# Expert stage of a top-2 mixture: expert weights copied three blocks ahead instead of two, outputs in four PSUM banks instead of two

## The edit

Copies of expert weights run three blocks ahead of the block that VectorE scales, in the same ring of four slots, and the first loop is preceded by three blocks' copies. The outputs of the blocks go round four PSUM banks (2 to 5) where they went round two (2 and 3), so that `outputs(i)` waits for the scaling of block i-4 and not i-2. Banks 4 and 5 hold maxima in the attention stage and nothing in the expert stage before.

```diff
@@ constants
-WLEAD = 2
+WLEAD = 3
@@ PSUM
-        ps_h, ps_o, ps_xt = banks[:, 0:2], banks[:, 2:4], banks[:, 6:8]
+        ps_h, ps_o, ps_xt = banks[:, 0:2], banks[:, 2:2 + WR], banks[:, 6:8]
@@ VectorE, scale_y
                 wait(dve, y_psum, i + 1)
-                nc.vector.tensor_scalar(blk_y[:, s % WR, :], ps_o[:, s % 2, 0:P], blk_in[:, s, C + 1:C + 2], None,
+                nc.vector.tensor_scalar(blk_y[:, s % WR, :], ps_o[:, s % WR, 0:P], blk_in[:, s, C + 1:C + 2], None,
                                         ALU.mult).then_inc(y_scaled, 1)
@@ TensorE, outputs
                 wait(pe, w2_copied, i + 1)
-                wait(pe, y_scaled, i - 1)
+                wait(pe, y_scaled, i - WR + 1)
                 for c in range(HC):
-                    last = nc.tensor.matmul(ps_o[:, s % 2, 0:P], hid[:, s % 2, c * P:(c + 1) * P],
+                    last = nc.tensor.matmul(ps_o[:, s % WR, 0:P], hid[:, s % 2, c * P:(c + 1) * P],
                                             w2_blk[:, s % WR, c * P:(c + 1) * P], start=(c == 0), stop=(c == HC - 1))
```

## What the kernel has to compute

```python
# x: (16, 128, 32, 32), float32
x = x + attention(ln_c(x), Wq, Wk, Wv, Wproj, bproj)      # 8 heads of 16, 1024 tokens an image
t = to_tokens(x)                                          # (16, 1024, 128)
dispatch, combine, _ = top2_gating(ln_t(t), w_gating)     # 16 experts, capacity 256 an image and expert
expert_inputs = einsum('bnd,bnec->ebcd', ln_t(t), dispatch)
hidden = relu(einsum('ebcd,edh->ebch', expert_inputs, w1))     # w1: (16, 128, 512)
expert_outputs = einsum('ebch,ehd->ebcd', hidden, w2)          # w2: (16, 512, 128)
t = t + einsum('ebcd,bnec->bnd', expert_outputs, combine)
return from_tokens(t, x)
```

## Where the time went without the edit

| | |
|---|---|
| median of 3 runs | 2466.99 us (2466.51 to 2470.71) |
| the profiled execution | 2465.24 us, span 2463.4 us |
| busy in the span | TensorE (PE) 2135.1 us, VectorE (DVE) 1888.8 us, ScalarE (ACT) 1472.6 us, GpSimd (POOL) 1039.5 us |
| granted TensorE clock over the span | 0.965 of full speed |
| weight copies of the expert stage | L1171 x272, 114.4 us busy; L1174 x272, 114.2 us busy |

### Its profile

How to read it: one execution, slowest core, us unless ns; L and a number is a source line. 1 busy time by engine, 2 the same in 40 slices (tenths; PEclk the granted TensorE clock), 3 DMA queues, 4 the chain that set the end, 5 groups by cost and what they waited for, 6 DMA issues and landing times. The chain is left out here.

```text
span 2463.4 us, 49403 instructions
## 1 busy us (share of the span) xinstructions
PE 2135.1 (87%) x14610; PEld 1168.7 (47%) x14610; DVE 1888.8 (77%) x4599; ACT 1472.6 (60%) x2881; POOL 1039.5 (42%) x1649
## 2 busy tenths in 40 slices
PE   6999999999999999999999999998379999999953
PEld 3333333333333333333333333333178998998952
DVE  6899999999989998999989989896245455555544
ACT  1777777777777677777777767677134444444410
POOL 2204434444443454434454443443544444444420
PEclk9999999999999999999999999999589999999975
DMA  4222313233232332313233132230622222222249
GB/s 116 53 46 52 70 35 63 53 67 65 40 66 48 62 60 52 69 36 65 51 66 72 34 65 51 52 65 16 187 62 62 62 62 62 64 62 62 63 138 289
DMA packets 134679, 170.39 MB, mean 69 GB/s; under 512 B 31118, under 2 KB 101140, under 8 KB 134450
## 3 DMA queue, kind: packets, MB, share of 16 engines
q1 hardware_dynamic: 117618, 134.24, 25.4%
q0 software_dynamic: 16896, 34.12, 3.9%
HBM read 64.86 MB, written 48.86 MB: 46 GB/s over the span
## 5 line engine op out<-in xcount | busy, mean ns | idle before, releaser
L858 DVE TENSOR_REDUCE sb_m_red<-banks 128x1 f32<-128x512 f32 x2048 | 1325.4, 678 | 150.8 <-PE banks L1279 149.3
L714 ACT ACTIVATE sb_arena_a<-banks 128x512 f32<-128x512 f32 x2048 | 1115.0, 599 | 438.9 <-PE banks L1303 415.5
L1279 PE MATMUL banks<-sb_arena_b 62*128 62x512 f32 x2048 | 813.5, 466 | 105.3 <-DVE sb_m_red L858 93.2
L1303 PE MATMUL banks<-sb_arena_b 64*128 64x512 f32 x2048 | 805.2, 462 | 7.1 <-ACT sb_arena_a L714 7.1
L1279 PEld LDWEIGHTS banks<-sb_arena_b 62*128 62x128 f32 x2048 | 346.1, 187 | 769.1 <-DVE sb_m_red L858 658.9
L1320 PE MATMUL banks<-sb_arena_a,sb_arena_d 128*32 128x512 f32 x4096 | 549.0, 608 | 6.5 <-ACT sb_arena_a L714 0.7
L697 POOL DMA_INDIRECT expert_out<-sb_arena_d x272 | 267.7, 984 | 312.5 <-DVE sb_arena_d L1182 271.5
L653 POOL DMA_INDIRECT sorted_rows<-sb_rows,sb_place x256 | 251.2, 981 | 341.8 <-PE banks L1303 312.7
L1303 PEld LDWEIGHTS banks<-sb_arena_b 64*128 64x128 f32 x2048 | 337.1, 185 | 28.6 <-ACT sb_arena_a L714 28.1
L1448 PE MATMUL banks<-sb_arena_d,sb_arena_c 128*128 128x128 f32 x2176 | 291.5, 277 | 46.3 <-issue 44.3
L834 ACT ACTIVATE sb_arena_c<-banks 128x512 f32<-128x512 f32 x272 | 162.4, 597 | 226.0 <-PE banks L1448 226.0
(11 more groups left out here) (144 smaller groups left out, 1634.9 us busy)
## 6 DMA issues: line engine op xcount, KB each, us to landing
sb_arena_b<-sb_arena_c SPq DMA_DIRECT2D x768, 64.0 KB, 2.3
sb_arena_d<-sorted_rows SPq DMA_DIRECT2D x272, 66.0 KB, 1.8
sb_arena_a<-expert_out SPq DMA_DIRECT2D x32, 512.0 KB, 5.5
sb_x_in<-in_x_dram SPq DMA_DIRECT2D x16, 512.0 KB, 3.8
sb_res<-in_x_dram SPq DMA_DIRECT2D x16, 512.0 KB, 3.5
sb_x_all<-sb_res SPq DMA_DIRECT2D x16, 512.0 KB, 3.1
out_dram<-sb_arena_a SPq DMA_DIRECT2D x16, 512.0 KB, 3.8
expert_out<-sb_arena_d POOLq DMA_INDIRECT x272, 2.2
```

The source lines that it names most:

```text
L714: nc.scalar.activation(probs[:, u % PRING, :], ps_score[:, u % RING, :], ACT.Exp, scale=SCALE).then_inc(exp_done, 1)
L858: nc.vector.tensor_reduce(out=m_red[:, s % 2, at:at + 1], in_=ps_max[:, m % SLOTS % RING, :], axis=AX.X, op=ALU.max).then_inc(max_taken, 1)
L1279: nc.tensor.matmul(ps_max[:, m % SLOTS % RING, :], qs[rows_of, g, l, half * HALF + t * P:half * HALF + (t + 1) * P], ks[rows_of, g, l, kh ...
L1303: nc.tensor.matmul(ps_score[:, u % RING, :], ks[rows_of, g, l, i * P:(i + 1) * P], qs[rows_of, g, l, half * HALF:(half + 1) * HALF], start ...
```

## A guess before measuring

TensorE was taken to bound the expert stage; removing about 1.7 us at each of 33 turn tops, about 56 us, gave 2467 - 56 = 2411, plus 1 us for remnants: 2412 us, range 2405 to 2424.

## On the chip

The kernel now needs 2.1% less time.

The changed kernel takes 2415.72 us (2412.82 to 2418.46) against 2466.75 us before on the same chip: ratio 0.9788, 95% interval 0.9776 to 0.98, so 51 us less. The ratios leave out one slow execution among all that were timed: 3436.68 us at a granted clock of 0.695, of the kernel with four banks and a lead of two.

A forecast was written before the change was run, and what follows sets the result against it.

The forecast's parts named there:

- What sets the pace: Expert stage: TensorE bounds it, busy 440 of 480 us at clock 1.00, idle in one place of every loop turn.
- The size: Tops of expert-stage turns: each loses about 1.7 us, 33 tops about 56 us, which the change removes.
- remnants: Expert stage: TensorE holes left after the change, 1 us added; 0.3 us a turn would leave 2421 us.
- The slack: Top of a turn: 1.89 us more lead against 1.6 to 1.7 lateness, w1 copy lands 0.2 to 0.3 us early.
- VectorE catches up: After the top of a turn: VectorE's 1.34 us of work a block lets it catch up within a few blocks.
- The banks: Expert-stage outputs: four banks keep TensorE clear of a scaling 3.6 us after the one before; two might nearly have done.
- The clock: Expert stage, rival: pauseless TensorE is granted less clock; at 0.79, 137 us more, kernel 2548 us; chance of slower 0.03.

## Review

### Why the prediction was right

The main cause is one late copy in each turn of eight blocks. At the top of a turn VectorE reads the expert numbers of the next eight blocks into registers, a read of 1.94 us, and with the branch and the arithmetic on them it starts nothing for 2.5 us. With weights copied two blocks ahead, the first w1 copy behind that pause came 1.6 us after TensorE could have used it, and a turn took 16.83 us on average. With three blocks ahead the same pause stands, but the copy has one block of 1.89 us more, and a turn takes 15.17 us. The lead of three alone, with the outputs left in two banks, took 2416.3 us (ratio to before 0.9775), and both parts together 2415.7 us (0.9788); the four banks alone left the time where it was (ratio 0.9996, 0.9986 to 1.0006).

- **What sets the pace.** Said: TensorE, with idle time only at the top of each turn. That held: its idle time before the hidden matmuls went from 46.3 us to 0.0, and nothing else took its place.
- **The size.** Said: 1.7 us at each of 33 tops, 56 us, and 2412 us with 1 us for remnants, in a range of 2405 to 2424. Measured: 2415.7 us, 51 us less. The term is a little too large: the stretch of the stage's hidden matmuls fell from 569.6 to 515.7 us, by 53.9. A mean full turn lost 16.83 - 15.17 = 1.66 us, and two of the 33 tops, the first and the last, had no full pause (VectorE 2.13 and 2.06 us, TensorE idle for 1.05 and 0.97 us instead of 1.43), so about 1.2 us each: 31 times 1.66 and twice 1.2 make 54. The part behind the stage took 1.6 us more in the profiled executions, which the sum had at nothing.
- **The slack.** Said: the copy lands 0.2 to 0.3 us before it is needed. It ended at 2002.26 and the matmuls started at 2002.70; as TensorE started 0.1 us behind a copy it waited for, that is 0.34 us. It was tested: with a second read at each top the pause grew by 1.92 us, TensorE lost 1.60 us a turn, and the kernel with the lead of three took 2469.6 us, as long as the one before (ratio 1.0, 0.9991 to 1.001). So the gain hangs on a slack of 0.32 us.
- **VectorE catches up.** Said: with 1.34 us of work a block, within a few blocks. Scalings were late for three blocks of a turn, then VectorE waited for TensorE again (0.7 to 0.8 us before each scaling). The 1.34 us is the sum of the durations of VectorE's instructions for a block; they overlap, and while it catches up its blocks start 0.99 us apart (w1 copies at 2001.83, 2002.83 and 2003.82), so it has more room than was said.
- **The banks.** Said: they keep TensorE clear of the late scaling, though two might nearly have done. Two do: with two banks and the lead of three the late scaling had ended 0.65 us before TensorE reused its bank. The copy for block i+3 stands ahead of the scaling of block i on VectorE, and the matmuls that need that copy stand ahead of the outputs that need the bank, so a longer pause holds TensorE at the copy first.
- **The clock.** The way to slower was that a TensorE without pauses is granted less clock. It wasn't: 1.00 from 1820 to 2250 us at 100% busy. The runs showed the opposite danger. With two reads and a lead of two, TensorE stood idle for about 3.36 us at 31 of the 33 tops, and behind 30 of these pauses the clock fell to its lower level (0.50 in the 1.2 us behind one of them), which cost 1.63 us each; that kernel took 2580.8 us, 111 us above before, where the longer pause alone would have made 64. Behind pauses of 1.43 us the clock had stayed at 1.00. The Trainium skill, "TensorE: Matmul & The Clock Gate", section "What's actually happening", says that the gate halves an idle array's clock and activity releases it. That kernel's trace agrees in the level, with 1.90 us for eight matmuls against 1.06, and in its return under matmuls. But a pause alone didn't settle it: the fall showed between the first matmul behind the pause and the ninth or later, sliding from turn to turn, and one pause of 3.36 us was followed by none.

What stays open: why the last stage's loads, 50.4 us before and 52.0 us after, took 1.6 us more. With the lead of two and four banks they took 51.2 us and with the lead of three and two banks 53.0 us, so their spread is as large, and nothing was tried on it. Open too is why one long pause left the clock alone, and why the place of the fall slides.

### What to carry to other kernels

Look for the idle time of the bounding engine that recurs once per loop turn, and ask what the engine that feeds it does at the top of the turn: register reads and branches stand as "issue" before an instruction and aren't in any busy time, yet here they were 2.5 us. The cure was not less work but one more step of lead, which cost TensorE nothing here, where the ring already had the slot; compare the lateness (1.6 us) with what one step gives (1.89 us), since 0.3 us more lateness would have begun to cost again. When an experiment adds a cost, look in its trace whether the cost is there before reading its time: a second read into the same registers left a single read in the compiled program.

### What the runs showed of the hardware that was not expected

- A longer pause of TensorE can cost more than its length: behind 1.43 us idle the clock stayed at 1.00, and behind 2.93 and 2.85 us (once each) too. Behind 30 of 31 pauses of 3.31 to 3.37 us it fell to the lower level (0.50), which made 1.93 us of further pause into 3.56 us a turn.
- Two reads of eight registers one after the other didn't overlap: with a second read VectorE's pause at the top of a turn went from 2.50 to 4.42 us, by 1.92, as long as one read (1.94).
- A scatter's issue on GpSimd (L697) took longer where it fell among VectorE's copies. Its row in the kernel before and in the changed one (shortest/median/longest in ns):

```profile
L697 POOL DMA_INDIRECT expert_out<-sb_arena_d x272: 982/982/1145, 1804.9 to 2372.0; - x136
```

```profile
L697 POOL DMA_INDIRECT expert_out<-sb_arena_d x272: 982/984/1618, 1805.1 to 2318.1; - x136
```

The long ones stand behind the top of a turn, where VectorE copies without a break while it catches up; in the changed kernel's timeline, there are about 1.6 us once a turn:

```profile
2003.82 0.42 DVE L1171 COPY sb_arena_c<-sb_arena_a 128x512 f32 x1
2003.88 1.62 POOL L697 DMA_INDIRECT expert_out<-sb_arena_d  x1 [2.58 <-DVE sb_arena_d L1182]
2004.15 0.42 DVE L1174 COPY sb_arena_c<-sb_arena_b 128x512 f32 x1
```

GpSimd's time in the scatters rose from 267.7 to 289.6 us, off the path. With the lead of three alone it was 289.2 us, with the four banks alone 267.6. The Trainium skill, "SBUF — State Buffer", section "SBUF: two separate sides", says that VectorE and GpSimd take turns at a shared pair of ports, held for a whole instruction. The rows agree with it, but no run here separated the two engines, so the cause is argued, not shown.
